# Mamba stage of a Mamba and windowed-attention kernel: C rows spread by DMA, drive in PSUM in six states, softplus sum and product with x on GpSimd

### Which function is being tuned?

```python
def _mamba(x, W_in, W_conv, b_conv, W_x, W_dt, b_dt, A_log, Dp, W_out):
    xp, z = jnp.split(x @ W_in.T, 2, axis=-1)
    xc = _silu(depthwise_conv(xp, W_conv) + b_conv)
    dt, Bm, Cm = jnp.split(xc @ W_x.T, [8, 24], axis=-1)
    dt = jax.nn.softplus(dt @ W_dt.T + b_dt)
    A = -jnp.exp(A_log)
    def step(h, inp):                       # 16 states n, over 1024 tokens
        dt_t, u_t, B_t, C_t = inp
        h = h * jnp.exp(dt_t[:, :, None] * A) + (dt_t * u_t)[:, :, None] * B_t[:, None, :]
        return h, jnp.einsum('bdn,bn->bd', h, C_t)
    ...
    y = (ys.transpose(1, 0, 2) + xc * Dp) * silu(z)
    return y @ W_out.T
out = x + 0.5 * (y_fwd + y_bwd)
```

### What was edited?

The C rows no longer go through TensorE, PSUM and ScalarE: the SyncE queue stores the C part of x_dbl in device memory once a pass, and spreads one row to 128 partitions by DMA in each state, into one of three buffers. In states 4, 9, 10, 11, 14 and 15 the drive of half 0 is written to the two PSUM banks that the state's B rows do not take. The softplus sum (dt = log part + relu part) and its product with x move from VectorE to GpSimd. The skip matrices take the place of the first half of `win`, once the taps have been formed from it. The lists that fix the order on each engine (`MAMBA_PE`, `MAMBA_ACT`, `MAMBA_DVE`, `MAMBA_POOL`) are new in all entries and are cut here; in the new lists the sum and product of half 0 stand on GpSimd between the reads of states 7 and 8 of the pass before, those of half 1 in states 12 to 14.

```diff
...
+MAMBA_SP = [
+    (1, 1, "cd"), (1, 2, "cd"), (1, 3, "cd"), (1, 4, "cd"), (1, 5, "cd"), (1, 6, "cd"), (1, 7, "cd"), (1, 8, "cd"),
+    (1, 9, "cd"), (1, 10, "cd"), (1, 11, "cd"), (1, 12, "cd"), (0, None, "cst"), (1, 13, "cd"), (1, 14, "cd"),
+    (1, 15, "cd"), (0, 0, "cd")]
+DRIVE_IN_PSUM = (4, 9, 10, 11, 14, 15,)
...
-    single = {f"c{c}": f"cc{c}" for c in range(2)} | {f"bc{c}": f"abc{c}" for c in range(2)} | {
-        f"o{c}": f"ao{c}" for c in range(2)} | {f"{a}{h}{c}": f"{b}{h}{c}" for a, b in (("x", "ax"), ("z", "az"), ("dt", "relu"))
-                                               for h in range(HALVES) for c in range(2)}
+
+    single = {f"bc{c}": f"abc{c}" for c in range(2)} | {f"o{c}": f"ao{c}" for c in range(2)} | {
+        f"{a}{h}{c}": f"{b}{h}{c}" for a, b in (("x", "ax"), ("z", "az"), ("dt", "relu")) for h in range(HALVES) for c in range(2)}
     slots, last, turn, pair = {}, [None] * 4, [0, 0], 1
-    for name, k in pe:
-        if name == "b":
-            pair = k % 2
-            banks, reader = [2 * pair, 2 * pair + 1], ("sc1", k)
-        elif name in single:
-            other = 1 - pair
-            banks, reader = [2 * other + turn[other]], (single[name], k)
-            turn[other] ^= 1
-        else:
-            continue
+
+    def take(name, k, banks, reader):
         slots[name, k] = banks[0], sorted({last[q] for q in banks if last[q]})
         for q in banks:
             last[q] = reader
+
+    for name, k in pe:
+        other = 1 - pair
+        if name == "b":
+            pair = k % 2
+            take("b", k, [2 * pair, 2 * pair + 1], ("sc1", k))
+            if k % D_STATE in DRIVE_IN_PSUM:
+                take("dr0", k, [2 - 2 * pair, 3 - 2 * pair], ("sc0", k))
+        elif name in single:
+            take(name, k, [2 * other + turn[other]], (single[name], k))
+            turn[other] ^= 1
     return slots
 
...
         AHEAD = 4
-        PE_SEQ, ACT_SEQ, DVE_SEQ, POOL_SEQ = [mamba_sequence(o) for o in (MAMBA_PE, MAMBA_ACT, MAMBA_DVE, MAMBA_POOL)]
+        C_AHEAD = 3
+        PE_SEQ, ACT_SEQ, DVE_SEQ, POOL_SEQ, SP_SEQ = [
+            mamba_sequence(o) for o in (MAMBA_PE, MAMBA_ACT, MAMBA_DVE, MAMBA_POOL, MAMBA_SP)]
         SLOTS = mamba_slots(PE_SEQ)
         LAST = D_STATE - 1
...
-        c_row = sb("c_row", [P, 2, SEQ])
+        c_row = sb("c_row", [P, C_AHEAD, SEQ])
...
-        skip = sb("skip", [P, 2, HALVES, P])
+
+        skip = win[:, :, 0:D_INNER].rearrange("p d (h n) -> p d h n", h=HALVES)
...
+                if name == "cd":
+                    COUNT[name, k] = 16 * (k // C_AHEAD + 1)
+                    continue
...
+        def drive_of(h, g):
+
+            if h:
+                return pair(g)
+            if ("dr0", g) in SLOTS:
+                return ps[:, SLOTS["dr0", g][0]:SLOTS["dr0", g][0] + 2, :]
+            return drive[:, :].rearrange("p (c n) -> p c n", c=HALF_BANKS)
...
+            @block.sync
+            def _(sp):
+                def store_c(s):
+                    after(sp, ("abc0", s), ("abc1", s), *[("cd", D_STATE * (s - 1) - 1 - i) for i in range(C_AHEAD)])
+                    sp.dma_start(c_rows[s % 2], x_dbl[D_STATE:2 * D_STATE, :]).then_inc(done["cst"], 16)
+
+                def spread_c(g):
+                    s, n = divmod(g, D_STATE)
+                    after(sp, ("cst", s), ("rd0", g - C_AHEAD), ("rd1", g - C_AHEAD))
+                    sp.dma_start(c_row[:, g % C_AHEAD, :], c_rows[s % 2, n].partition_broadcast(P)).then_inc(c_spread[g % C_AHEAD], 16)
+
+                stages = {"cst": store_c, "cd": spread_c}
+                for name, k in SP_SEQ:
+                    stages[name](k)
+                after(sp, *[("cd", 2 * BATCH * D_STATE - 1 - i) for i in range(C_AHEAD)])
+
...
-                def c_rows(c):
-                    def stage(g):
-                        after(pe, ("split", g // D_STATE))
-                        rows(free(f"c{c}", g), g, D_STATE + g % D_STATE, c).then_inc(done[f"c{c}"], 1)
-                    return stage
...
+                act.wait_ge(taps_ready, 2)
...
-                        after(act, (f"bc{c}", s), ("split", s - 1), *[(f"dt{h}{k}", s - 1) for h in range(HALVES) for k in range(2)])
+                        after(act, (f"bc{c}", s), ("split", s - 1), ("cst", s - 1), *[(f"dt{h}{k}", s - 1) for h in range(HALVES) for k in range(2)])
...
-                def copy_c(c):
-                    def stage(g):
-                        after(act, (f"c{c}", g), ("rd0", g - 2), ("rd1", g - 2))
-                        act.copy(c_row[:, g % 2, cols(c)], bank(f"c{c}", g)).then_inc(done[f"cc{c}"], 1)
-                    return stage
...
-                def add_relu(h):
-                    def stage(s):
-                        after(dve, (f"ln{h}", s), (f"relu{h}0", s), (f"relu{h}1", s))
-                        x = dt[:, s % 2, h, :]
-                        dve.tensor_tensor(x, x, dtx[:, s % 2, h, :], ALU.add).then_inc(done[f"ar{h}"], 1)
-                    return stage
-
-                def times_xc(h):
-                    def stage(s):
-                        after(dve, (f"ar{h}", s), (f"sx{h}", s))
-                        dve.tensor_tensor(dtx[:, s % 2, h, :], dt[:, s % 2, h, :], xc[:, s % 2, h, :], ALU.mult).then_inc(done[f"tx{h}"], 1)
-                    return stage
-
                 def drive_half(h):
                     def stage(g):
                         after(dve, ("b", g), (f"tx{h}", g // D_STATE))
-                        if h == 0:
-                            after(dve, ("sc0", g - 1))
-                        to = pair(g) if h else drive[:, :].rearrange("p (c n) -> p c n", c=HALF_BANKS)
-                        dve.tensor_tensor(to, dtx[:, g // D_STATE % 2, h, :].rearrange("p (c n) -> p c n", c=HALF_BANKS), pair(g),
+                        if h:
+                            after(dve, ("dr0", g))
+                        else:
+                            after(dve, *SLOTS.get(("dr0", g), (None, [("sc0", g - 1)]))[1])
+                        dve.tensor_tensor(drive_of(h, g), dtx[:, g // D_STATE % 2, h, :].rearrange("p (c n) -> p c n", c=HALF_BANKS), pair(g),
                                           ALU.mult).then_inc(done[f"dr{h}"], 1)
                     return stage
 
                 def scan(h):
                     def stage(g):
                         after(dve, (f"dec{h}", g), (f"dr{h}", g), (f"rd{h}", g - 2))
-                        force = pair(g).rearrange("p c n -> p (c n)") if h else drive[:, :]
+                        force = drive_of(h, g).rearrange("p c n -> p (c n)")
                         dve.tensor_tensor_scan(state[:, h, g % 2, :], decay[:, h, g % AHEAD, :], force,
                                                0.0, ALU.mult, ALU.add).then_inc(done[f"sc{h}"], 1)
                     return stage
@@ -516,8 +524,8 @@
                         dve.scalar_tensor_tensor(out=r, in0=y, scalar=0.5, in1=r, op0=ALU.mult, op1=ALU.add).then_inc(done[f"ao{c}"], 1)
                     return stage
 
-                stages = {"split": split_bc, **halved("ar", add_relu), **halved("tx", times_xc), **halved("dr", drive_half),
-                          **halved("sc", scan), **halved("gm", gate), **banked("ao", add_output)}
+                stages = {"split": split_bc, **halved("dr", drive_half), **halved("sc", scan),
+                          **halved("gm", gate), **banked("ao", add_output)}
...
-                        after(pool, (f"sc{h}", g), ("cc0", g), ("cc1", g), (f"y{h}", g - 2))
-                        pool.tensor_tensor(read[:, h, g % 2, :], state[:, h, g % 2, :], c_row[:, g % 2, :],
+                        after(pool, (f"sc{h}", g), ("cd", g), (f"y{h}", g - 2))
+                        pool.tensor_tensor(read[:, h, g % 2, :], state[:, h, g % 2, :], c_row[:, g % C_AHEAD, :],
                                            ALU.mult).then_inc(done[f"rd{h}"], 1)
                     return stage
 
-                stages = halved("rd", read_out)
+                def add_relu(h):
+                    def stage(s):
+                        after(pool, (f"ln{h}", s), (f"relu{h}0", s), (f"relu{h}1", s))
+                        x = dt[:, s % 2, h, :]
+                        pool.tensor_tensor(x, x, dtx[:, s % 2, h, :], ALU.add).then_inc(done[f"ar{h}"], 1)
+                    return stage
+
+                def times_xc(h):
+                    def stage(s):
+                        after(pool, (f"ar{h}", s), (f"sx{h}", s))
+                        pool.tensor_tensor(dtx[:, s % 2, h, :], dt[:, s % 2, h, :], xc[:, s % 2, h, :], ALU.mult).then_inc(done[f"tx{h}"], 1)
+                    return stage
+
+                stages = {**halved("rd", read_out), **halved("ar", add_relu), **halved("tx", times_xc)}
                 for name, k in POOL_SEQ:
                     stages[name](k)
...
+        c_rows = nc.dram_tensor("c_rows", (2, D_STATE, SEQ), F32).ap()
```

(38 more changed lines are left out.)

### What does the profiler show before the change?

How to read it: one execution, slowest core, us unless ns; L and a number is a source line. 1 busy time by engine, 2 the same in 40 slices (tenths; PEclk the granted TensorE clock), 3 DMA queues, 4 the chain that set the end, 5 groups by cost and what they waited for, 6 DMA issues and landing times.

```text
span 4136.8 us, 111854 instructions
## 1 busy us (share of the span) xinstructions
PE 3851.8 (93%) x43680; PEld 2565.3 (62%) x43680; DVE 3437.3 (83%) x3472; ACT 3062.8 (74%) x7158; POOL 3119.0 (75%) x2330
## 2 busy tenths in 40 slices
PE   5899999999867999999999999999999999999998
PEld 2333333333325777777777777777777777777775
DVE  3899989999956888788887888788887888788885
ACT  5655655656535888888887888788888888788885
POOL 0566666566737988888888888888888888888883
PEclk8899999999887999999999999999999999999999
DMA  1000000000010000000000000000000000000001
GB/s 41 0 0 1 0 1 0 1 0 0 1 49 5 12 2 15 2 16 2 15 2 5 13 2 15 2 6 12 15 2 2 16 2 15 2 6 2 3 2 42
DMA packets 12022, 34.56 MB, mean 8 GB/s; under 512 B 2404, under 2 KB 4328, under 8 KB 10608
## 3 DMA queue, kind: packets, MB, share of 16 engines
q1 hardware_dynamic: 11504, 27.41, 1.9%
HBM read 23.21 MB, written 4.19 MB: 7 GB/s over the span
## 4 chain that ended last, share of the span: by engine, by line
PE 65%; issue 2%; ACT 2%; DVE 0%; POOL 0%; POOLq 0%; ACTq 0%; DVEq 0%
PE ps L958 16%; PE ps L888 13%; PE ps L947 9%; PE ps L899 8%; PE ps L935 6%; PE ps L983 5%; PE ps L996 3%; PE ps L920 1%; PE ps L910 1%; PE ps L965 1%; PE ps L971 1%; ACT prob L1089 0%; PE ps L870 0%; ACT mixed L1098 0%; ACT w_qk L1018 0%
## 5 line engine op out<-in xcount | busy, mean ns | idle before, releaser
L529 POOL TENSOR_TENSOR read<-state,c_row 128x1024 f32<-128x1024 f32 x256 | 684.6, 2691 | 503.2 <-ACT c_row L440 199.4
L1344 POOL TENSOR_TENSOR resid<-resid,sq 128x1024 f32<-128x1024 f32 x384 | 909.5, 2374 | 4.4 <-DVE sq L1198 3.7
L1366 POOL TENSOR_TENSOR resid<-resid,rnorm 128x1024 f32<-128x1024 f32 x384 | 724.9, 1904 | 17.8
L958 PE MATMUL ps<-mixed,w_vo 128*128 128x128 f32 x6144 | 717.5, 275 | 3.0 <-ACT mixed L1098 2.3
L958 PEld LDWEIGHTS ps<-mixed,w_vo 128*128 128x128 f32 x6144 | 708.2, 192 | 12.8 <-issue 4.6
L888 PE MATMUL ps<-w_qk,xs_parts 128*128 128x512 f32 x2304 | 644.6, 416 | 46.9 <-issue 18.3
L1089 ACT ACTIVATE prob<-ps,stat 128x64 f32<-128x64 f32 x3072 | 650.8, 382 | 0.6 <-DVE stat L1218 0.5
L1198 DVE TENSOR_TENSOR sq<-ps,rope_l 128x1024 f32<-128x1024 f32 x384 | 462.6, 1205 | 123.4 <-ACT sq L1051 123.4
L341 PE MATMUL mamba_ps<-read,ident 128*128 128x512 f32 x1024 | 537.8, 659 | 3.3 <-POOL read L529 3.3
L1211 DVE TENSOR_TENSOR resid<-ps,rope_l 128x1024 f32<-128x1024 f32 x384 | 464.5, 1210 | 70.6 <-ACT sq L1051 63.6
L888 PEld LDWEIGHTS ps<-w_qk,xs_parts 128*128 128x128 f32 x2304 | 417.5, 193 | 164.9 <-issue 80.4
(11 more groups left out here) (141 smaller groups left out, 6221.4 us busy)
## 6 DMA issues: line engine op xcount, KB each, us to landing
w_stage<-w_qk_hbm SPq DMA_DIRECT2D x6, 1024.0 KB, 4.9
vo_stage<-w_v_hbm SPq DMA_DIRECT2D x6, 512.0 KB, 3.5
vo_stage<-w_o_hbm SPq DMA_DIRECT2D x6, 512.0 KB, 4.4
xn<-x_hbm SPq DMA_DIRECT2D x4, 512.0 KB, 5.4
kept<-resid SPq DMA_DIRECT2D x8, 256.0 KB, 3.1
resid<-kept SPq DMA_DIRECT2D x8, 256.0 KB, 4.4
out_hbm<-resid SPq DMA_DIRECT2D x8, 256.0 KB, 2.0
w_stage<-w_hbm SPq DMA_DIRECT2D x6, 341.0 KB, 3.0
```

The source lines that it names most:

```text
L529: pool.tensor_tensor(read[:, h, g % 2, :], state[:, h, g % 2, :], c_row[:, g % 2, :], ALU.mult).then_inc(done[f"rd{h}"], 1)
L958: last = pe.matmul(bank[:, 0:P], w_vo[:, l % 2, head_at(place_h), :], mixed[:, odd, place_h, :], start=place_h == 0, stop=place_h == HEADS ...
L1344: pool.tensor_tensor(qk[:, tile % 2, cols], qk[:, tile % 2, cols], sq[:, 1 + part, :], ALU.add).then_inc(done[f"rotated{part}"], 1)
L1366: pool.tensor_tensor(heads, heads, norms, ALU.mult).then_inc(done[f"normed{part}"], 1)
```

### How fast was the old version?

| what | value |
|---|---|
| median of three runs | 4139.14 us (4131.43 to 4139.19) |
| profiled execution, its own time | 4138.62 us |
| its span | 4136.8 us |
| busy TensorE, VectorE, ScalarE, GpSimd | 3851.8, 3437.3, 3062.8, 3119.0 us |
| mean granted TensorE clock | 0.964 |
| 128x512 matmuls for B and C rows (L310), 300 to 1000 us | 337, 136.8 us |
| copies of C rows (L440), 300 to 1000 us | 168, 96.4 us |
| GpSimd busy in each 100 us from 300 to 1000 us | 60.59 to 68.69 us |
| DMA loads of 512 KB, issue to landing | 3.5 us (vo_stage from w_v_hbm) to 5.4 us (xn from x_hbm) |

### What did the forecast say?

The prediction took VectorE to set the pace in the Mamba stage: 77 us saved in eight passes, less 6 for collisions and 3 for filling the pipeline, 68 us less, so 4070 us, range 4036 to 4102.

### Faster or slower?

The kernel now needs 2.4% less time.

The kernel after takes 4035.47 us (median of four runs, 4032.66 to 4040.28), the kernel before 4137.19 us beside it: ratio 0.9758, 95% interval 0.9741 to 0.9774, 102 us less. The profiled execution's span went from 4136.8 to 4034.0 us. The forecast started from 4139.14 us; the ratio 0.9758 makes 4039 us of that.

A forecast was written before the change was run, and what follows sets the result against it.

The forecast's parts named there:

- the VectorE path: Mamba stage: VectorE, busy 91 to 94 us in every 100, sets the pace; removing its work gives 68 us less.
- C rows off the path: TensorE loses 13 us and ScalarE 18 us a pass; shorter B-row waits and PSUM drives' bank use counted as equal.
- Scans: six of 16 states at 0.40 us each: VectorE scans: drive from PSUM 2.27 us, not 2.67, saves 2.4 us a pass; more GpSimd collisions give 6 us back.
- Sum and product moved: Softplus sum and product with x leave VectorE: 3.6 and 2.4 us a pass, plus 1.2 us waiting for the logarithm.
- Filling the pipeline: Start of the Mamba stage: GpSimd's slower sum and product cost some 3 us.
- DMA of 512 KB a state: C-row loads land in 3.5 to 5.4 us, with three buffers and over 7 us a state.
- The way to a slower kernel: Spread rows, B rows and shared banks chain; VectorE waits 1 us more per state, 4199 us; slower given 0.05.

### Why the forecast had the direction right and the gain too small

**The main cause.** The kernel became 102 us faster (4137 to 4035 us), and most of that comes from the C rows leaving TensorE. With that part of the change alone the kernel took 4052.5 us; VectorE's waits for B rows, between the first scan and the last, fell from 57.9 to 3.7 us. With the C-row matmuls put back, read by nobody and with no copy behind them, the waits were 41.8 us again and 68 of the 86 us saved in that stretch were gone. TensorE works through a fixed list. Each C-row matmul took 0.50 us there, and before such matmuls the queue stood until a scan had freed the bank, 93.6 us in all in that kernel (over all its matmuls it stood 102 us for scans there, and still 78 us in the kernel without the C-row matmuls); the B rows that VectorE waited for stood behind it. Of the 68 us, 38 are these waits. Another 19 lie in the scans that read their drive from SBUF: what these take over 2265 ns each, their surcharge, was 53.7 us before, 34.4 us with the C rows by DMA alone, and 53.2 us with the matmuls put back, so their collisions with GpSimd depend on TensorE's C rows too, by a path that is not shown. With the matmuls cut to 64 columns (290 ns each) 28 of the 68 us came back, so at least that much is their time; the rest, between remaining time and waits for a bank, stays open. The remaining 18 of the 86 us go with the copies on ScalarE and the third buffer, which no run parts.

**The forecast** was 4070 us (4036 to 4102), 69 us faster, by the VectorE path. The measured time lies half a microsecond under the range, and the measured ratio to before, 0.9758, just above the 0.9751 that the lower bound stands for: the direction held, the middle of the forecast was 33 us short of the 102 us gained. One term was set to nothing, others were mis-sized, some of them against each other, and VectorE's new waits on itself were not in it.

- *C rows off the path, the shorter wait for B rows counted as equal to the banks that the PSUM drives take.* This is the step that failed: it stood at nothing and was worth most of the gain, 87 us when made alone. TensorE was busy for 92% of the steady part (640.9 of 700 us) and VectorE's waits named it: 30.6 us in 700, 58 us from the first scan to the last. What was counted against it was small: VectorE's waits for B rows were 13.3 us after, where C by DMA alone has 3.7 and the kernel after with all drives in SBUF 3.4, so the PSUM drives cost about 10 us of waits.
- *Scans: six of 16 states at 0.40 us each, less 6 us for more collisions, 13 us in all.* The SBUF scans' surcharge fell from 53.7 to 3.1 us, 51 us less; 19 of these came with the C rows by DMA alone. In the kernel before, 0.40 us was a mean over two kinds: a scan that begins with more than 0.1 us of a GpSimd operation still to run (3.3 us on average, up to 4.3) and all others (2.27 to 2.28 us). The mechanism, a collision, was right and shown: with the SBUF scan moved to first place in nine states the surcharge was 46.6 us and the kernel took 4071.8 us; with all drives in SBUF it took 4115.5 us. What was missed is that whoever starts first goes first, so that the new order, PSUM scan first and SBUF scan second, spares nine of the ten states that still read SBUF (68 of their 72 scans took at most 2270 ns; state 0, where it goes first, has 2334 ns). The Trainium skill, page "SBUF — State Buffer", section "Who interferes with whom", says that a VectorE instruction with two SBUF inputs and a GpSimd one that reads SBUF lock each other out for a whole instruction, by order of issue; the trace agrees, as in the kernel before a scan that found GpSimd at work ended 2.15 us after it, and in the kernel after a read that started 0.17 us behind a scan ended 2.17 us after the scan.
- *Sum and product moved, 58 us with their wait.* Before, they took 44.0 us and close to 10 us of waits between the first scan and the last. Put back on VectorE in the kernel after they cost 35 us of the total. Right in kind, somewhat too large.
- *What the forecast did not have: waits of VectorE on itself.* The change makes VectorE hold the second drive until its own first drive is done. It starts 1.36 us after the first and not 1.13, 0.23 us a state and nearly 30 us in 128. Without this wait the kernel took 4014.4 us, 21 us less. The new order adds a second one of the kind, which no run takes out: with the SBUF scan second, the next drive often waits for the scan just ahead of it. 69 such drives start about 0.13 us behind the scan, where C by DMA alone has 10, and a drive that waits for nothing overlaps the scan by 0.08 us; that makes some 12 us, an estimate from these counts. The Trainium skill, page "VectorE: DVE Perf Modes", section "The DRAIN you can't avoid", says that a semaphore after each of eight copies cost nothing extra; in this trace an instruction that waits for the one just before it starts 0.23 us later, and the measurement decides.
- *Filling the pipeline, 3 us.* The first scan came 9.1 us later, and the reason given, GpSimd's slower sum and product, is not the main one: with both back on VectorE it still came at 122.9 us and not 123.6. With the C rows by DMA alone it came at 116.3 us; the rest comes with the other parts of the change, which no run separates. The split of the B and C rows on VectorE, which reads two SBUF operands, went from 10.6 to 20.0 us and was not counted. It is an SBUF collision too: in its new place it starts about 0.6 us after a GpSimd operation and ends 1.08 us after it. GpSimd's added work is not the cause, as the split is as slow (2.8 us) with sum and product back on VectorE; with the halves exchanged it started when GpSimd's operation had under 0.1 us left and took 1.2 us.
- *DMA of 512 KB a state, 3.5 to 5.4 us to landing, hidden.* It took 3.6 us, and no GpSimd wait names it. The way to a slower kernel, a chain of late rows at 1 us a state, did not happen: the waits for B rows were 13.3 us in all.

In sum, between the first scan and the last: C rows by DMA 86 us; on top of that 56 us for sum and product, 5 us for the scans (29 us of duration less, 24 us of gaps more, of which 10 are waits for B rows and some 12 the waits on the scan just ahead), less 33 us for the drives and 6 us for the split: 107.5 us. These are parts of VectorE's time and not prices of single changes: put back alone, sum and product cost 35 us and not 56.

### What carries over to other kernels?

Before calling work "off the path", look at who the pace setter waits for: here a queue with a fixed order that was busy for 92% was named by those waits, and making its extra matmuls shorter gave back part of their time (28 us for 53 us less of matmuls), while taking them out altogether gave back 68 us. Where VectorE reads two SBUF operands and GpSimd works beside it, sort that group by what GpSimd was doing at its start before multiplying its mean, and try it right behind one that reads at most one SBUF operand: here it then began ahead of GpSimd's next operation in 68 of 72 cases. A wait on the instruction just ahead on the same engine cost 0.23 us a time between the drives here; it pays to ask whether the order already gives it.

### What did the runs show of the hardware?

- The duration that the profile gives an SBUF scan holds the time it stood for GpSimd: 2265 to 2284 ns free, up to 4506 ns when the two met (with the C rows by DMA alone). GpSimd's reads stretch the same way, from 2.36 to 4.27 us in the kernel after, when VectorE came first.
- Neighbours on VectorE with no wait on each other overlap by 0.08 to 0.09 us in the records; with a wait on the one just ahead there is idle time instead, 0.13 us between the drives and 0.09 us between a drive and its scan.
- A row matmul cut from 512 to 64 columns went from 502 to 290 ns only.
